# A deformable cross-attention and mixture-of-experts layer on eight cores: the spread table is built on chip, the kv bias comes as two rows, and later loads move into SyncE's order

## The diff under test

The spread table was loaded whole (128 x 32 x 128 in bf16, 1,024 KB). Now two small constants are loaded (`marks`: 128 x 160 in bf16, 40 KB), and VectorE adds them, broadcast, in eight pieces of 128 x 512; row `ONE` of the table holds the ramp in every column block, and the other rows have their mark in every column. The kv bias was loaded with 120 equal rows (240 KB), and TensorE turned it into differences of neighbours with a matmul, of which only rows 0 and 120 are not zero; now these two rows are loaded into a cleared tile and multiplied by 0.5 and -0.5. The loads of the second element, of the expert biases, of the expert weights (now in four pieces with a semaphore each) and of the tables become stages of SyncE's order. Three waits are added in the norm stages. All moments in `PLAN` and `DIFFER` are new; those of the first element that concern loads, positions and fetches are shown.

```diff
@@ -96,10 +96,11 @@
...
+    s[0, R_ENDS], s[S2, R_ENDS] = 0.5, -0.5
...
@@ -110,10 +111,10 @@
...
-    spread = np.zeros((P, SPREAD, P), np.float32)
+    spread = np.zeros((P, SPREAD + P), np.float32)
     for s in range(SPREAD):
-        spread[3 * s:3 * s + 3, s, :S2 + 1] = 1
-        spread[ONE, s, :S2 + 1] = 1 - np.arange(S2 + 1)
+        spread[3 * s:3 * s + 3, s] = 1
+    spread[ONE, SPREAD:] = 1 - np.arange(P)
...
 DIFFER = {
     0: {
-        "setup_parts": -10, "setup_keep": -54, "setup_positions": -39.25, "setup_positions_out": -51.5,
-        "setup_queries": -36.25, "setup_queries_hi": -32.25, "setup_differences": -37.75, "setup_biases": -10.5,
...
-        "fetch": (-20.75, -18, -15.5, -14.5, -12.75, -12.75, -10.25, -6.5, -6, -4.5, 4, 6.25),
...
-        "times_q": (4, 12, 12.25), "store_ix": -44.25, "positions": -14.75, "head_weights": 31.25, "load_stream": 4.25,
...
+        "setup_spread": (-41.75, -33.5, -30.25, -16.75, -11.25, -6.5, 0.5, 3), "load_first": -45.25,
+        "load_router": -57.5, "load_experts": (-55, -33.25, -29, -8.25), "load_tables": -19.25, "setup_parts": -40.5,
+        "setup_keep": -58, "setup_positions": -53.75, "setup_positions_out": -57.5, "setup_queries": -34.5,
+        "setup_queries_hi": -29.25, "setup_differences": -41.75, "setup_biases": -43.75,
+        "setup_experts": (-33.75, -25, -17, 11.75), "setup_experts_hi": (-26, -17.5, -13, 23.75),
...
+        "fetch": (-29, -27.5, -23, -21.5, -20.5, -16.5, -15.25, -9.75, -9.5, -9.25, -8.5, 6.25),
...
+        "times_q": (6.25, 9.25, 12.5), "store_ix": -45, "positions": -26.25, "head_weights": 31, "load_stream": 32,
...
@@ -576,7 +582,8 @@
...
-        kv_w_loads = [(flat(wkv_sb[:, :, :]), wkv), (bkv_sb, bkv)]
+        kv_w_loads = [(flat(wkv_sb[:, :, :]), wkv)]
+        ends_loads = [(dbias[0:S2 + 1:S2, :], bkv[0:S2:S2 - 1, :])]
...
@@ -663,20 +670,18 @@
             load(pos_w_loads, pos_w_loaded)
             load_ctx(Batch(0))
             load(kv_w_loads, kv_w_loaded)
-            load([(flat(spread[:, :, :]), spread_d.bitcast(BF16))], spread_loaded)
+            sp.wait_ge(dbias_clear, 1)
+            load(ends_loads, ends_loaded)
+            load([(marks[:, :], spread_d.bitcast(BF16))], spread_loaded)
             load([(wq_il_sb, wq_il)], wq_il_loaded)
-            load_x(Batch(1))
-            load_ctx(Batch(1))
-            load(moe_loads, moe_loaded)
-            load([(we_sb, we)], we_loaded)
-            load(tables_loads, tables_loaded)
-
-            sp.wait_ge(pos_begun, 2)
+
 
             def positions(b):
 
                 if b.has(2):
                     sp.wait_ge(spread_full, ND * (b.n - 1))
+                else:
+                    sp.wait_ge(pos_begun, 2)
...
             for s in MOMENTS:
+                for _ in due("load_first", s):
+                    load_x(Batch(1))
+                    load_ctx(Batch(1))
+                for _ in due("load_router", s):
+                    load(moe_loads, moe_loaded)
+                for _, n in due("load_experts", s):
+                    cols = slice(n * WE_COLS, (n + 1) * WE_COLS)
+                    load([(we_sb[:, cols], we[:, cols])], we_loaded[n])
+                for _ in due("load_tables", s):
+                    load(tables_loads, tables_loaded)
...
             def norm_apply(b):
+                dve.wait_ge(moments_done, QT * (b.n + 1))
...
+            def setup_spread(n):
+                if n == 0:
+                    dve.wait_ge(spread_loaded, 16)
+                rows_of = slice(GH * ROW_UNITS.index(DIRECT[n]), GH * ROW_UNITS.index(DIRECT[n]) + GH)
+                nc.vector.tensor_tensor(spread[:, rows_of, :],
+                                        marks[:, rows_of].rearrange("p (s c) -> p s c", c=1).broadcast_to([P, GH, P]),
+                                        marks[:, SPREAD:].rearrange("p (s c) -> p s c", s=1).broadcast_to([P, GH, P]),
+                                        ALU.add).then_inc(spread_built, 1)
+
             def setup_differences():
-                dve.wait_ge(setup_mm, 4)
-                nc.vector.tensor_copy(dbias[:, :], gather_ps[0][:, :]).then_inc(setup_v, 1)
+                dve.wait_ge(ends_loaded, 16)
+                nc.vector.tensor_scalar(dbias[:, :], dbias[:, :], rowc(R_ENDS), None, ALU.mult).then_inc(setup_v, 1)
                 dve.wait_ge(setup_v, 7)
...
             def setup_experts(n):
                 cols = slice(n * WE_COLS, (n + 1) * WE_COLS)
-                if n == 0:
-                    dve.wait_ge(we_loaded, 16)
+                dve.wait_ge(we_loaded[n], 16)
...
                 for b, n in due("spread", s):
-                    if b.n == 0 and n == 0:
-                        pe.wait_ge(spread_loaded, 16)
+                    if b.n == 0:
+                        pe.wait_ge(spread_built, n + 1)
                     spread_out(b, DIRECT[n])
...
-                        nc.tensor.matmul(gather_ps[0][:, :], diff, bkv_sb, start=True, stop=True).then_inc(setup_mm, 1)
```

More of the change, by code:

```diff
@@ L77 @@
 R_SCALE, R_SHIFT, R_ONE, R_LESS, R_POW, R_EPS, R_RAMP, R_KEYS = range(8)
-R_VALUES = 8
+R_VALUES, R_ENDS = 8, 9
 S_LOC, S_ALL = 0, Q
@@ L152 @@
[L152 to L167, removed]
@@ new lines @@
+    "position_rest": -6.25, "position_mid": -0.25, "position_low": -2.75, "context": -10, "context_out": -8.75,
+    "keys_values": (-8, -3.5), "differences": -3.5, "queries": (-0.5, -0.5), "queries_out": (1, 1.5),
+    "spread": (2.5, 4, 6.25, 7.5, 11.5, 12.5, 15.5, 18.5), "bound": (3, 4, 7.25, 8.5, 11.75, 13.25, 15.75, 17.75),
+    "fetch": (-0.25, 6.25, 6.25, 7, 7, 7, 8.5, 12.5, 14.5, 16.25, 16.5, 22.75),
+    "relu": (2.75, 3, 4.5, 5, 5.25, 7.25, 7.75, 7.75, 8.75, 16, 17.25, 19.75),
+    "cap": (3.75, 3.75, 5, 5, 7.25, 7.25, 9.75, 12.75, 16.25, 17, 18.75, 19.75),
@@ new lines @@
+    "gather": (4, 5.5, 6.75, 10, 10.25, 13.5, 16.5, 17.25, 19.75, 21.75), "gather_out": (5.75, 17.5, 21.75),
+    "times_q": (7.25, 9.75, 13), "load": -40, "store_ix": -1, "positions": 8.25, "head_weights": 47,
+    "load_stream": 54.5, "store": 127.5, "score": (24.5, 24.5, 24.75, 26.25), "soft_top": 27.75, "soft_less": 29.25,
+    "exponentials": 30.75, "soft_total": 30, "soft_inverse": 30.25, "soft_weights": 32.75, "prob_hi": 35.75,
+    "prob_rest": 34.25, "prob_mid": 37.25, "prob_low": 35.5,
@@ L179 @@
[L179 to L183, removed]
@@ L190 @@
[L190 to L195, removed]
@@ L196 @@
[L196 to L200, removed]
@@ L201 @@
-        "weigh_job": (69.25, 69.25, 70.5, 75.5, 75, 77.5, 79, 81.25), "add_parts": (66.5, 66.5), "add_experts": 81.75,
-        "key_out": (-0.25, 4.75, 7.5, 13, 17.25, 17.25, 19.75),
-    },
-    1: {
[L205 to L219, removed]
-        "add_values": (38.25, 39, 39.5, 40.25, 40.5, 41.75, 42, 42.25), "fold": 43.5, "project": (53.5, 53.5),
-        "residual": 41.75, "finish": 54.5, "moe_moments": 57.75, "moe_norm": 49.75, "moe_apply": 59,
-        "moe_transpose": 60.5, "mx_t_out": 59.75, "mx_split": 60.25, "mx_upper": 63.5, "mx_lower": 53.25,
-        "router": 62.5, "moe_total": 65.75, "best": 66.75, "chosen": 67.75, "others": 68.25, "gate": 68.25,
-        "expert": (69.5, 70, 70, 71.75, 75, 77.75, 79.5, 79.75),
-        "weigh_job": (68.5, 70.5, 73, 77, 77.5, 80.25, 80.5, 81), "add_parts": (72.25, 72.75), "add_experts": 86,
-        "key_out": (2.25, 7.75, 11.5, 15.25, 16, 19, 21.5),
-    },
@@ new lines @@
+        "keys_values": (-51, -11), "differences": -19.25, "queries": (-9.25, -6.5), "queries_out": (-25.75, -21.75),
+        "spread": (-5.25, -0.5, 8.25, 9.5, 12.5, 14.5, 16.75, 17.75),
+        "bound": (-9.25, 1.75, 2.5, 7, 9, 13.75, 14.75, 18.5),
+        "fetch": (-29, -27.5, -23, -21.5, -20.5, -16.5, -15.25, -9.75, -9.5, -9.25, -8.5, 6.25),
+        "relu": (-5.75, -1.75, 0.25, 1, 6.5, 8.75, 9.25, 11, 11.25, 12.75, 19.5, 20.5),
+        "cap": (-5.5, -0.75, 1.75, 1.75, 7.25, 9.75, 10.5, 11, 12.75, 18.25, 19.5, 21),
@@ new lines @@
+        "logits_max": 62.75, "moe_exponentials": 64.75, "moe_total": 64.75, "moe_inverse": 65.75, "moe_weights": 66.25,
+        "best": 68, "chosen": 68.75, "others": 69.25, "expert": (68.25, 68.25, 72, 72, 72, 77, 78.75, 80.5),
+        "weigh_job": (70, 70.25, 70.75, 73.25, 72.25, 78.5, 79.25, 81), "add_parts": (71.25, 71.25),
+        "add_experts": 77.75, "key_out": (2.25, 2.75, 6, 9.75, 14.5, 20, 20.5),
+    },
+    1: {
+        "norm_stats": -38.75, "norm": -32, "norm_apply": -37, "x_transpose": -24.25, "xn_t_out": -28.75,
+        "xn_split": -36.75, "xn_upper": -24.25, "xn_lower": -28, "offsets": -23.5, "position_start": -26.75,
+        "position_turns": -23, "position_modulo": -22.5, "position_below": -18.25, "position_wrap": -17.5,
+        "position": -12.25, "position_hi": -12, "position_rest": -15.25, "position_mid": -9.5, "position_low": -9,
+        "context": -63.5, "context_out": -35.25, "keys_values": (-20.25, -12), "differences": -12.25,
```

(153 more changed lines are left out.)

177 lines of the change are left out of this document (37 added, 140 removed).

## The program it belongs to

```
x: (64, 256, 256) fp32; ctx: (64, 120, 256); 16 heads of 16, 5 sample points a head
n    = layernorm(x)
K, V = ctx @ Wk.T + bk, ctx @ Wv.T + bv
Qp   = n @ Wq.T + bq
off  = Qp @ Woff.T + boff                       # a position for each query, head, point
ix   = position from mod(ref + off + loc, sign_lens)    # sign_lens from mask
sk, sv = 0.5 * linear interpolation of K, V at ix       # zero outside 0..119
attn = softmax(Qp . sk / 4, over the 5 points)
x    = x + (sum of attn * sv) @ Wo.T + bo
r    = softmax(layernorm(x) @ Wr.T + br), all but the best 2 of 8 set to 0
x    = x + sum over experts of r[e] * (layernorm(x) @ We[e].T + be[e])
```

## Where the time went without the edit

| | before |
|---|---|
| time, median of 3 runs | 430.29 us (430.06 to 439.44) |
| profiled execution's own time | 426.5 us |
| its span on the slowest core | 424.9 us (cores: 414.2 to 424.9) |
| granted TensorE clock of that core | 0.950 of full speed |
| busy: TensorE, VectorE, ScalarE, GpSimd | 83%, 77%, 65%, 48% of the span |
| chain that ended last | TensorE 56%, VectorE 15%, issue 12%, ScalarE 7%, DMA 5% |
| moved by DMA | 65.93 MB, mean 155 GB/s |

### Its profile

The page is one execution under the profiler, slowest core; times in us unless marked ns, Lnnn a source line. Parts: engine busy times, 40 slices in busy tenths (PEclk is TensorE's granted clock), DMA queues, the critical chain, the costliest instruction groups (busy, mean ns, idle before and its releaser), DMA issues.

```text
span 424.9 us, 10239 instructions; the slowest of 8 cores (414.2 to 424.9 us)
## 1 busy us (share of the span) xinstructions
PE 351.9 (83%) x3056; PEld 221.8 (52%) x3056; DVE 326.7 (77%) x717; ACT 276.2 (65%) x384; POOL 202.5 (48%) x189
## 2 busy tenths in 40 slices
PE   2234776986878799999999899999999898888795
PEld 2122342542435456565657576665666565666563
DVE  2185485586889689999998898889888888988553
ACT  0124999899998667959968769878789562211110
POOL 2033412402773177549443683595338546656413
PEclk9978797998999799999999999999999999998979
DMA  6947587676783935664465644680756400101000
GB/s 177 287 174 221 163 267 212 191 251 200 194 248 87 301 101 179 176 225 140 136 187 178 198 148 112 231 278 19 205 164 249 145 19 2 37 2 49 3 25 25
DMA packets 29247, 65.93 MB, mean 155 GB/s; under 512 B 6802, under 2 KB 15794, under 8 KB 28938
## 3 DMA queue, kind: packets, MB, share of 16 engines
q1 hardware_dynamic: 28383, 65.26, 49.9%
q10 hardware_dynamic: 811, 0.02, 0.1%
HBM read 61.41 MB, written 2.49 MB: 150 GB/s over the span
## 4 chain that ended last, share of the span: by engine, by line
PE 56%; DVE 15%; issue 12%; ACT 7%; DMA 5%; SPq 1%; ACTq 1%; POOL 1%; DVEq 1%; POOLq 0%
PE expert_ps L1698 15%; PE gather_ps L1536 12%; PE spread_ps L1517 5%; PE misc L1558 3%; PE misc L1591 3%; DMA boff_sb<-in_boff_col 3%; DVE clip_d L1068 3%; PE misc L1634 3%; PE expert_ps L1693 3%; PE spread_ps L1698 3%; ACT clip_r L890 2%; PE misc L1577 2%; ACT clip_r L896 2%; PE misc L1650 2%; DVE prod_v L1216 2%
## 5 line engine op out<-in xcount | busy, mean ns | idle before, releaser
L890 ACT ACTIVATE clip_r<-clip_r,cons 128x1024 f32<-128x1024 f32 x96 | 108.5, 1144 | 5.5 <-DMA clip_r<-units_ix 5.5
L896 ACT ACTIVATE clip_r<-clip_r 128x1024 f32<-128x1024 f32 x96 | 98.5, 1051 | 1.4
L816 POOL TENSOR_TENSOR sum_v<-sum_v,prod_v 128x512 f32<-128x512 f32 x56 | 72.9, 1310 | 42.0 <-DVE prod_v L1216 41.6
L1068 DVE TENSOR_SCALAR clip_d<-spread_ps 128x1024 f32<-128x1024 f32 x64 | 77.8, 1215 | 18.7 <-PE spread_ps L1517 18.7
L1536 PE MATMUL gather_ps<-clip_r,dkv 128*32 128x256 f32 x768 | 60.4, 399 | 10.4 <-ACT clip_r L896 7.5
L808 POOL TENSOR_TENSOR gathered<-gathered,q_x 128x512 f32<-128x512 f32 x24 | 31.4, 1308 | 55.4 <-ACT gathered L907 55.4
L1698 PE MATMUL expert_ps<-we_hi,mx_lo 128*128 128x512 f32 x104 | 52.6, 506 | 0.0
L1517 PE MATMUL spread_ps<-pos,spread 128*128 128x256 bf16 x256 | 40.9, 285 | 7.6 <-DVE clip_d L1068 5.8
L1536 PE MATMUL gather_ps<-clip_d,dkv 128*32 128x256 f32 x512 | 41.5, 395 | 3.5 <-DVE clip_d L1068 3.4
L1216 DVE TENSOR_TENSOR prod_v<-misc,gathered 128x512 f32<-128x512 f32 x56 | 38.3, 684 | 7.7 <-PE misc L1558 6.8
L1698 PE MATMUL expert_ps<-we_lo,mx_hi 128*128 128x512 f32 x104 | 42.4, 408 | 0.0
(11 more groups left out here) (148 smaller groups left out, 641.7 us busy)
## 6 DMA issues: line engine op xcount, KB each, us to landing
clip_r<-units_ix SPq DMA_DIRECT2D x96, 512.0 KB, 5.1
x_sb<-in_x SPq DMA_DIRECT2D x8, 256.0 KB, 6.2
gathered<-in_we SPq DMA_DIRECT2D x1, 2048.0 KB, 17.1
stream<-in_x SPq DMA_DIRECT2D x8, 256.0 KB, 5.5
out<-stream SPq DMA_DIRECT2D x8, 256.0 KB, 2.3
spread<-in_spread SPq DMA_DIRECT2D x1, 1024.0 KB, 14.7
ctx_sb<-in_ctx SPq DMA_DIRECT2D x8, 120.0 KB, 6.1
pr_part<-pr_parts SPq DMA_DIRECT2D x24, 40.0 KB, 2.5
```

Source lines behind the costliest of these rows:

```text
L816: nc.gpsimd.tensor_tensor(s, s, prod_v[:, (m - HP) % VB, :], ALU.add).then_inc(sum_v_done[m % HP], 1)
L890: nc.scalar.activation(clip_of(b, u), clip_of(b, u), ACT.Relu, bias=rowc(R_RAMP), scale=-1.0).then_inc(relu_done, 1)
L896: nc.scalar.activation(clip_of(b, u), clip_of(b, u), ACT.Relu, bias=1.0, scale=-1.0).then_inc(cap_done, 1)
L1068: nc.vector.tensor_scalar(clip_of(b, u), spread_ps[:, :], 0.0, 1.0, ALU.max, ALU.min).then_inc(bound_done, 1)
```

## Forecast, written ahead of the run

TensorE was taken to bound the kernel from 150 us on, leaving the start to gain: -7 (bias) -1.7 (matmul) +1 (builds) +1 (later loads against fetches), about -7 us, gave 423 us, range 414 to 430.

## Measured

New time over old: 0.9637, so faster.

The changed kernel takes 414.81 us (median of 4 runs, 413.69 to 414.90), the kernel before 430.62 us in the same comparison; the ratio is 0.9637 with a 95% interval from 0.9609 to 0.9665. The forecast was 423 us. On the two chips of the experiments the kernel before took 425.48 and 425.86 us, so its time there is about 1% lower than in the first comparison; in the first comparison its profiled execution took 426.5 us, and that of the changed kernel 414.81. The slowest core of the profiled execution spans 413.2 us (cores: 407.6 to 413.2), where before it was 424.9 (414.2 to 424.9).

The account below looks back on a forecast made before the run.

Parts of the forecast that it names:

- Which way, and how much: Whole kernel: about 7 us less, to 423 us; chances 0.40 faster by over 2%, 0.55 within 2%, 0.05 slower.
- the sum: Whole kernel: -7 for the bias, -1.7 matmul, +1 builds, +1 later loads against fetches, about -7 us.
- The bulk loads hold the offset bias back: At the start, tiny bias loads share engines with bulk loads; bias would land at 10 to 12 us, not 17.9.
- the 2.9 MB left ahead of the positions' store: Start loads still ahead of the store; at 285 GB/s they would be in by about 12 us.
- An earlier start makes an earlier end: An earlier first fetch starts ScalarE's busy stretch from 80 to 100 us earlier, and TensorE's stretch after it too.
- The change takes nothing out of TensorE's stretch from 150 us on: From 150 us on TensorE bounds the kernel, busy 191.95 of 200 us; the change removes none of that.
- The builds: Eight table builds added on VectorE, about 5.5 us in all, of which 1 us counted ahead of the first clips.
- The matmul of the kv bias: The fp32 matmul on the chain at the start goes away, saving 1.72 us.
- the later loads against the fetches: Loads moved behind the positions' store compete with the fetches; charged at +1 us.
- The slower way: All 5.5 us of builds precede the clips and late loads hold fetches back: about 437 us; slower by over 2%: 0.05.

## Review

### Why the prediction was right on the start and wrong on the gain

The main cause of the measured gain is the new orders of the engines, for which the prediction had no term. The kernel before with only these orders (and their three added waits) took 417.99 us against 425.86 (ratio 0.9795, interval 0.9726 to 0.9863); the changed kernel with the old orders took 426.70 us against 425.48 (ratio 1.0000, 0.9958 to 1.0042). What the rest of the change brings on top of the new orders lies between about 3 us, by the medians of two comparisons (414.81 us), and about 7 us, by their ratios (0.9637).

- **Which way, and how much: the way right, the size wrong, by a missing term.** Forecast was 423 us, 7 us less; measured were 414.81 us, 15.8 us less than the 430.62 of the same comparison. The time lies in the range, 414 to 430, near its lower end; the size was more than twice the forecast. About 5 us of it belong to the comparison: in the two comparisons of the experiments the kernel before took 425.48 and 425.86 us, and its profiled execution in the first took 426.5. What made it slower in the first comparison was not tried. The step that failed is that the sum had nothing for the new orders: the stretch from 150 us on was taken as untouched, because TensorE was busy there for 191.95 of 200 us. The new orders alone are worth 7.9 us by the medians.
- **The bulk loads hold the offset bias back: right, but not by the bytes counted.** It was to land 6 to 8 us earlier; its wait on the slowest core fell from 12.43 to 7.24 us, so 5.2. The prediction let it land when the 2.9 MB left ahead of the positions' store were in. But with the later loads issued at once again, some 5,270 KB in all, the bias add still started at 10.0 to 13.6 us on all cores, while with the whole spread table and kv bias loaded (the kernel before in the new orders) it started at up to 18.8 us. So the smaller loads of these two made the difference, and the expert weights behind the store gave the bias nothing that shows. (The total of the kernel before, put at 5.4 MB, is some 6,490 KB by its issues.) The Trainium skill ("DMA: Bandwidth & Descriptors", "Queues, rings and completion order") states that a DMA engine takes turns, a packet at a time, between the queues that have work for it. That the tiny loads on ScalarE's queue land late beside SyncE's bulk loads, and are not held up further by what is queued behind these, agrees with it; no run here tells turns from load on the memory.
- **An earlier start makes an earlier end: right between the cores of one kernel, wrong as a rule.** The prediction took the earlier first fetch to move all later stretches forward. In the kernel before, the four cores with an early bias ended 2.7 to 10.7 us before the other four, and with the new orders alone 7.6 us of later bias made one core 8.4 us longer than another. But in the changed kernel with the old orders the positions were stored at 20.9 to 24.3 us on all cores, where the slowest core of before has 28.50, and the time did not change. On its slowest core TensorE was 5.1 us ahead at 150 us, and did 187.67 us of work from 150 to 350 us where the kernel before did 191.95. A stop of 3.0 us within the scores, which no core of the kernel before has, a longer wait of the output projection for GpSimd (3.6 us in place of 2.1) and a wait of 1.6 us for a load are the largest differences there.
- **The change takes nothing out of TensorE's stretch from 150 us on: right on the work, wrong on the order.** The busy time is 351.03 us against 351.94. But a dense stretch is no proof that its order costs nothing. With the new order only for what begins after 120 us, the kernel took 417.33 us against 425.86; with the new order only for what begins before, 421.86 us. By the medians the later part is the larger, though the intervals overlap. With the new later part the projection's wait for GpSimd (2.1 to 2.5 us on the cores of the kernel before) is gone, and the stop in the late scores is on no core; TensorE does 192.38 us of work from 150 to 350 us on the slowest core, against 187.78 with the old later part behind the new start and 191.95 in the kernel before.
- **Small terms.** The builds cost 5.4 us on VectorE, 5.5 were said, and 1.27 us of them stand on the chain, 1 was said. The matmul of the kv bias, 1.72 us, is off the chain. For the later loads against the fetches 1 us was charged; with them issued at once the kernel took 415.19 us (ratio 0.9737, against 0.9637 in the first comparison), so their place is worth between nothing and about 4 us. A fetch now takes 6.5 us to land where it took 5.1.
- **The slower way**, builds ahead of the clips and late loads in the fetches' way, did not come: the first clip of a fetched unit starts at 38.49 us in place of 42.17. Of the 8.0 us by which the store is earlier, 4.3 are lost before that clip, as ScalarE's copies of the queries, ahead of it in both orders, start only 3.4 us earlier. The changed kernel in the old orders has its first clips no later (35.1 to 38.9 us on its cores, against 35.8 to 39.4) and gains nothing, so the gain is not carried by the first clip alone.

Not settled: which moves within the new orders make the difference, and how much of it is the stop. The two halves were told apart, the engines were not, and no run took the stop away alone.

### What to carry to other kernels

In a kernel whose engines each run a fixed order, the lead of an earlier start can be lost behind it; look for the lead at several times of the span and on all cores, not only at the start and on the slowest. A diff that also replaces the order of every engine has a term of its own in the sum, and "TensorE is busy 96% there" does not bound it, since the idle time before and after the dense stretch moves too. To price it, run the old code in the new orders and the new code in the old ones; a cut by time (what has begun by a moment in one order, the rest in the other) tells early from late.
